# Graph attention with a layer norm on one core: the last two tiles' deviations found in one piece of code

## The chip, the cores and the metric

The kernel runs on one core of a Trainium2 chip. The metric is the device time of one execution in microseconds (us); lower is better. A core has TensorE (PE: matrix products), VectorE (DVE), ScalarE (ACT), GpSimd (POOL) and SyncE (SP, which only issues transfers here). Each has its own queue of instructions, worked off in order; queues meet only through semaphores.

## The reference, cut to what matters

For each of 4096 rows a local attention over the neighbours that `adj` lists (about 1% of 4096), one global and one own score; the result is compared with the masked input, added to `x`, and each row is layer-normalised over its 256 values:

```python
local_scores = jnp.where(adj_matrix, lQ @ lK.T * scale, -1e9)
...
res = le / denom @ lV + ge / denom * gV + ee / denom * eV
x_recon = jnp.maximum(res, masked_x)
...
y = x + x_recon
m = jnp.mean(y, axis=-1, keepdims=True)
v = jnp.var(y, axis=-1, keepdims=True)
return (y - m) / jnp.sqrt(v + 1e-05)
```

## The kernel before

The 4096 rows are 32 tiles of 128 rows (`TILES`), one row to a partition. VectorE first packs the adjacency into words and decodes lists of at most 320 neighbours outside the own tile (`pack`, `decode`, `compact`, `masks`, `select`); GpSimd gathers the listed rows by indirect transfers. Then a hand-written software pipeline runs over the tiles. Each engine has a loop over `n`, and in turn `n` it does the early steps of tile n + 1 to n + 3, the products of tile n, and the end of tile n - 1.

The end of tile t goes over four engines. TensorE multiplies the weights with the values (L897, L900; semaphore `Op`). VectorE's `epilogue(t)` makes `rden` (L662), `acc` (L664, waits for `Op`), `acc2` (L668), `y` and its sum (L675), and `mean` (L678). ScalarE takes the sum of squared deviations, `squares`/`square` (L487). Then the inverse deviation is found: for tiles 0 to 29 GpSimd's `inverse_deviation` does it (L335, L339, L341; semaphore `pw`). For the last two tiles (`LAST = 2`) VectorE's own `inverse_deviation` does it with an integer first guess and three Newton steps: `ve` (L684), two steps for `guess` (L686, L688), three times `root` (L695, L697), `rstd` (L701) and `shift` (L702), eleven instructions, each of which but the last waits for the one before it (semaphores `newton` and `root`). ScalarE normalises, `o_t = y * rstd + shift` (L503, semaphore `norm`), and SP stores 128 KB (L287). `y`, `mean`, `square`, `rstd`, `shift` and `o_t` have two buffers each, by the parity of t; `guess` and `root` have one.

Behind its loop VectorE makes the verdict, whether any list was too long or any row without a neighbour: two reductions (L733, L735), two small steps (L737, L739). TensorE sums it over the partitions (L929), and VectorE writes it as an integer to `general_i` (L741). SP, behind its last store, waits until both output semaphores have counted all 32 stores (L289). Then the block ends. All five engines meet at a barrier, whose rows in the profile have line 931. In the next block each engine loads `general_i` into a register (`value_load`) and, where it isn't zero, runs a slow general version of the kernel in its place. It is zero for these inputs. A last barrier (line 59) ends the program.

Of the kernel before, what the change touches and what calls it, by code (L numbers as in the profile page):

```python
# [5 lines left out]
F32 = mybir.dt.float32  # L6
F16 = mybir.dt.float16
I32 = mybir.dt.int32
# [48 lines left out]
def build(nc, x, adj, masked_x, Wlq, Wlk, Wlv, blv, Wgq, Wgk, Wgv, bgv, Wes, Wev, bev, out):  # L57
    ctx = ExitStack()
    with ctx:
# [93 lines left out]
        stats = [sb(f"stats{i}", [P, 6]) for i in range(2)]  # L153
        mv = [sb(f"mv{i}", [P, 2]) for i in range(2)]
        ve = [sb(f"ve{i}", [P, 1]) for i in range(2)]
        guess = sb("guess", [P, 2], I32)
        root = sb("root", [P, 6])
        ysum = [sb(f"ysum{i}", [P, 1]) for i in range(2)]
        mean = [sb(f"mean{i}", [P, 1]) for i in range(2)]
        square = [sb(f"square{i}", [P, 1]) for i in range(2)]  # L160
# [54 lines left out]
        @block.sync  # L215
        def _(sp):
            def load_pair(p):
                b, _ = adj_slot(p)
                if adj_earlier(p) is not None:
                    sp.wait_ge(s("or1"), adj_earlier(p) + 1)  # L220
                sp.dma_start(adj_b[b], adj[bass.ts(p, 2 * P), :].rearrange("(j p) n -> p j n", p=P)).then_inc(s(f"adj{b}"), 16)

            def load_x(i):
                a, b = PIECES[i]
                sp.dma_start(held[:, a:b, :], rows(x)[:, a:b, :]).then_inc(s(f"x{i}"), 16)

            def x_in_table(i):
                a = slice(i * N // 4, (i + 1) * N // 4)
                sp.dma_start(table[a, 0:D], x[a, :]).then_inc(s("table_x"), 16)

            def masked_in(t):
                if t >= ROWS:
                    sp.wait_ge(s("masked"), t - ROWS + 1)
                sp.dma_start(m_row[t % ROWS][:, :], masked_x[bass.ts(t, P), :]).then_inc(s(f"m{t % ROWS}"), 16)

            def mask_in(t):
                if t >= ROWS:
                    sp.wait_ge(s("bias"), 2 * (t - ROWS + 1))
                sp.dma_start(mask_own[t % ROWS][:, :], adj[bass.ts(t, P), bass.ts(t, P)]).then_inc(s(f"own{t % ROWS}"), 16)

            def own_in(t):
                if t >= RINGS:
                    sp.wait_ge(s("y"), t - RINGS + 1)
                sp.dma_start(x_own[:, t % RINGS, :], x[bass.ts(t, P), :]).then_inc(s(f"xown{t % RINGS}"), 16)

            load_x(0)
            load_x(1)
            load_pair(0)
            load_pair(1)
            load_x(2)  # L250
            load_pair(2)
            load_pair(3)
            load_x(3)
            for t in range(3):
                masked_in(t)
            for t in range(ROWS):
                mask_in(t)
            load_pair(4)
            x_in_table(0)
            x_in_table(1)  # L260
            load_pair(5)
            x_in_table(2)
            x_in_table(3)
            for t in range(3):
                own_in(t)
            for t in range(3, 6):
                masked_in(t)

            sp.wait_ge(s("v_out"), 16 * HALVES)
            load_pair(6)  # L270
            load_pair(7)

            for n in range(TILES + 2):
                if tile(n + 3):
                    own_in(n + 3)
                if tile(n + 6):
                    masked_in(n + 6)
                if tile(n + 8):
                    mask_in(n + 8)
                if n in (1, 2, 5, 6, 8, 9):  # L280
                    load_pair({1: 8, 2: 9, 5: 10, 6: 11, 8: 12, 9: 13}[n])
                if n in (14, 15):
                    load_pair(n)
                if tile(n - 1):
                    t = n - 1
                    sp.wait_ge(s("norm"), t + 1)
                    sp.dma_start(out[bass.ts(t, P), :], o_t[t % 2][:, :]).then_inc(s(f"out{t % 2}"), 16)  # L287
            for b in range(2):
                sp.wait_ge(s(f"out{b}"), 8 * TILES)  # L289

        @block.gpsimd
        def _(pool):
# [80 lines left out]
        def _(act):  # L373
# [93 lines left out]
            for n in range(-2, TILES + 1):  # L467
# [15 lines left out]
                if tile(n - 1):  # L483

                    t = n - 1
                    act.wait_ge(s("mean"), t + 1)
                    a_.activation(squares[:, :], y[t % 2][:, :], ACT.Square, scale=-1.0, bias=mean[t % 2][:, :],  # L487
                                  accum_out=square[t % 2][:, :]).then_inc(s("square"), 1)
                if tile(n + 1):
# [2 lines left out]
                    act.wait_ge(s("E"), t + 1)  # L492
                    a_.activation(SE[t % 3][:, 0:DEN], SE[t % 3][:, 0:DEN], ACT.Exp, scale=-1.0, bias=negm_all[:, t, :],  # L493
                                  accum_out=SE[t % 3][:, DEN:DEN + 1]).then_inc(s("exp"), 1)
                if tile(n - 1):
                    t = n - 1
                    if t < TILES - LAST:
                        act.wait_ge(s("pw"), 3 * t + 3)
                    else:
                        act.wait_ge(s("newton"), 8 * (t - TILES + LAST) + 8)  # L500
                    if t >= 2:
                        act.wait_ge(s(f"out{t % 2}"), 16 * (t // 2))
                    a_.activation(o_t[t % 2][:, :], y[t % 2][:, :], ACT.Identity, scale=rstd[t % 2][:, :],  # L503
                                  bias=shift[t % 2][:, :]).then_inc(s("norm"), 1)
# [11 lines left out]
        def _(dve):  # L516
# [142 lines left out]
            def epilogue(t):  # L659
# [11 lines left out]
                if t >= 2:  # L671
                    dve.wait_ge(s("norm"), t - 1)
                if t >= 2:
                    dve.wait_ge(s("pw" if t < TILES - LAST + 2 else "newton"), 3 * (t - 1) if t < TILES - LAST + 2 else 8)
                v_.tensor_tensor_reduce(out=y[b][:, :], in0=acc2[b][:, :], in1=x_own[:, t % RINGS, :], scale=1.0, scalar=0.0,  # L675
                                        op0=ALU.add, op1=ALU.add, accum_out=ysum[b][:, :]).then_inc(s("y"), 1)
                dve.wait_ge(s("y"), t + 1)
                v_.tensor_scalar(mean[b][:, :], ysum[b][:, :], 1.0 / D, None, ALU.mult).then_inc(s("mean"), 1)  # L678

            def inverse_deviation(t):  # L680

                b, k = t % 2, 8 * (t - TILES + LAST)
                dve.wait_ge(s("square"), t + 1)
                v_.tensor_scalar(ve[b][:, :], square[b][:, :], 1.0 / D, EPS, ALU.mult, ALU.add).then_inc(s("newton"), 1)  # L684
                dve.wait_ge(s("newton"), k + 1)
                v_.tensor_scalar(guess[:, 0:1], ve[b][:, :].bitcast(I32), 1, None, ALU.logical_shift_right).then_inc(s("newton"), 1)  # L686
                dve.wait_ge(s("newton"), k + 2)
                v_.tensor_scalar(guess[:, 1:2], guess[:, 0:1], -1.0, float(GUESS), ALU.mult, ALU.add).then_inc(s("newton"), 1)  # L688
                r = guess[:, 1:2].bitcast(F32)
                for i, c in enumerate((-3.0, -12.0, -768.0)):  # L690
                    if i:
                        dve.wait_ge(s("root"), 3 * (t - TILES + LAST) + i)
                    else:
                        dve.wait_ge(s("newton"), k + 3)
                    v_.scalar_tensor_tensor(root[:, 3 + i:4 + i], r, ve[b][:, :], r, ALU.mult, ALU.mult).then_inc(s("newton"), 1)  # L695
                    dve.wait_ge(s("newton"), k + 4 + i)
                    v_.scalar_tensor_tensor(root[:, i:i + 1], root[:, 3 + i:4 + i], c, r, ALU.add, ALU.mult).then_inc(s("root"), 1)  # L697
                    r = root[:, i:i + 1]
                dve.wait_ge(s("root"), 3 * (t - TILES + LAST) + 3)
                dve.wait_ge(s("norm"), t - 1)  # L700
                v_.tensor_scalar(rstd[b][:, :], r, -1.0 / 8192.0, None, ALU.mult).then_inc(s("newton"), 1)  # L701
                v_.tensor_scalar(shift[b][:, :], r, mean[b][:, :], 1.0 / 8192.0, ALU.mult, ALU.mult).then_inc(s("newton"), 1)  # L702

            for p in range(4):
                pack(p)
# [9 lines left out]
            for n in range(-1, TILES + 1):  # L715
                if tile(n - 1):
                    epilogue(n - 1)
                if tile(n - 1) and n - 1 >= TILES - LAST:
                    inverse_deviation(n - 1)
                if tile(n + 1):  # L720
                    scores(n + 1)
                if n in PACKS:
                    pack(PACKS[n])
                if n in (1, 9, 17):
                    decode(1 + n // 8)
                elif n in (2, 10, 18):
                    compact(1 + n // 8)
                elif n in (3, 11, 19):
                    masks(1 + n // 8)
                elif n in (4, 12, 20):  # L730
                    select(1 + n // 8)
# [5 lines left out]
            v_.tensor_scalar(verdict[:, 2:3], verdict[:, 1:2], -SURE, verdict[:, 0:1], ALU.add, ALU.max).then_inc(s("verdict"), 1)  # L737
            dve.wait_ge(s("verdict"), 3)
            v_.tensor_scalar(verdict[:, 3:4], verdict[:, 2:3], 0.0, None, ALU.is_gt).then_inc(s("verdict"), 1)  # L739
            dve.wait_ge(s("verdictp"), 1)  # L740
            v_.tensor_copy(general_i[:, :], bank[7][:, 0:1]).then_inc(s("verdict"), 1)  # L741

# [202 lines left out]
        @gblock.sync  # L945
        def _(sp):
            general = sp.value_load(general_i[0:1, 0:1], min_val=0, max_val=P)
            with sp.If(general != 0):
                for b, a in ((blv_g, blv), (bev_g, bev), (bgv_g, bgv)):
                    sp.dma_start(b, a.rearrange("(a n) -> a n", a=1).broadcast_to([P, D])).then_inc(s("g_w"), 16)  # L950
# [177 lines left out]
```

## Time and profile before

| | |
|---|---|
| median of 3 runs | 304.84 us (304.66 to 305.42) |
| profiled execution, own time | 306.07 us |
| its span, first to last instruction | 304.2 us |
| PE busy | 271.3 us, 89% of the span |
| DVE busy | 195.4 us, 64% |
| ACT busy | 172.6 us, 57% |
| POOL busy | 161.8 us, 53% |

The profile is of one execution. Its span leaves out 1.87 us (306.07 - 304.2) that lie around it. Busy time counts no register, branch, semaphore or transfer-issuing instructions, so the end of the program, which consists of these, shows up in no share; it is read from the sequencers' rows (names with a q, as SPq).

### The profile page before, as it was taken

The numbers are of one execution on the slowest core, as the hardware profiler recorded it, in microseconds if no ns is written. First come the engines' busy times: TensorE is split into PE (matmuls) and PEld (weight loads), VectorE is DVE, ScalarE is ACT, GpSimd is POOL, SyncE is SP. The second block draws the span as 40 slices with busy tenths as digits, with TensorE's granted clock in tenths as the row PEclk, the third lists the DMA queues.
The fourth block names the chain that finished last, engine by engine and source line by source line (L and its number), as shares of the span: only waits on it lengthen the run. The fifth ranks groups of instructions, "written<-read, shape, count | busy, mean of one in ns | idle before, by whom it ended". The sixth has DMA issues, their size and how long they took to land. (4 is left out here: it accounts for less than half of the span.)

```text
span 304.2 us, 5712 instructions
## 1 busy us (share of the span) xinstructions
PE 271.3 (89%) x1628; PEld 232.4 (76%) x1628; DVE 195.4 (64%) x704; ACT 172.6 (57%) x481; POOL 161.8 (53%) x214
## 2 busy tenths in 40 slices
PE   2947999989997999799999999999999999999950
PEld 2836898768785888587788877788888888888830
DVE  0599536800999699558898678799885433444373
ACT  2505462444647654655767566666766767767631
POOL 6000000847787554768776488875665666565110
PEclk9995999996999999799999999999999999999995
DMA  7999999969269742985895348875644565544000
GB/s 248 388 397 348 357 364 389 361 215 331 79 175 325 284 142 77 309 292 145 277 312 166 110 136 245 287 216 170 185 146 140 152 177 180 167 127 134 25 18 34
DMA packets 44468, 65.65 MB, mean 216 GB/s; under 512 B 8851, under 2 KB 35222, under 8 KB 44438
## 3 DMA queue, kind: packets, MB, share of 16 engines
q1 hardware_dynamic: 31104, 38.28, 37.8%
q0 software_dynamic: 6800, 20.98, 22.9%
q10 hardware_dynamic: 6534, 6.03, 6.0%
q8 instruction: 13, 0.21, 0.3%
q14 instruction: 17, 0.14, 0.1%
HBM read 56.89 MB, written 12.58 MB: 228 GB/s over the span
## 5 line engine op out<-in xcount | busy, mean ns | idle before, releaser
L328 POOL DMA_INDIRECT vals<-table,idx_all x87 | 94.6, 1088 | 41.7 <-issue 28.1
L653 DVE CUSTOM_DVE_ANT_0 SE<-bank,bias 128x448 f32<-128x448 f32 x32 | 20.0, 624 | 55.7 <-PE bank L879 53.9
L900 PE MATMUL bank<-vals,PT 128*128 128x256 f32 x192 | 47.7, 385 | 0.0
L879 PE MATMUL bank<-xTl,TT 128*128 128x320 f32 x128 | 40.4, 438 | 5.0 <-ACT xTl L511 5.0
L900 PEld LDWEIGHTS bank<-vals,PT 128*128 128x128 f32 x192 | 37.4, 195 | 5.3
L503 ACT ACTIVATE o_t<-y,shift,rstd 128x256 f32<-128x256 f32 x32 | 19.2, 599 | 35.5 <-POOL shift L341 31.0
L349 POOL DMA_INDIRECT vals<-in_x,idx_all x9 | 11.0, 1221 | 49.4 <-issue 49.4
L763 PE MATMUL bank<-wlv,xT_all 128*128 128x256 f32 x128 | 31.6, 403 | 5.2 <-ACT held L395 5.2
L787 PE MATMUL bank<-mT,A 128*128 128x128 f32 x256 | 35.0, 281 | 1.1 <-ACT mT L409 1.1
L925 PE MATMUL bank<-wevx,mT 128*128 128x259 f32 x128 | 34.2, 390 | 0.0
L787 PEld LDWEIGHTS bank<-mT,A 128*128 128x128 f32 x256 | 31.9, 196 | 1.7 <-ACT mT L409 1.7
L763 PEld LDWEIGHTS bank<-wlv,xT_all 128*128 128x128 f32 x128 | 25.6, 206 | 9.1 <-issue 5.6
L879 PEld LDWEIGHTS bank<-xTl,TT 128*128 128x128 f32 x128 | 21.8, 191 | 11.2 <-ACT xTl L511 6.2
L472 ACT COPY PT<-bank 128x512 f32<-128x512 f32 x32 | 18.9, 591 | 18.8 <-PE bank L867 18.7
L914 PE MATMUL bank<-ident,vals 128*128 128x128 f32 x192 | 26.9, 277 | 0.9 <-DMA vals<-table,idx_all 0.9
L914 PEld LDWEIGHTS bank<-ident,vals 128*128 128x128 f32 x192 | 23.5, 144 | 4.5 <-DMA vals<-table,idx_all 1.3
L493 ACT ACTIVATE SE<-SE,negm_all 128x450 f32<-128x450 f32 x32 | 21.5, 672 | 8.9 <-DVE negm_all L657 8.6
L511 ACT COPY xTl<-bank 128x320 f32<-128x320 f32 x64 | 23.5, 417 | 4.3 <-PE bank L914 4.3
L925 PEld LDWEIGHTS bank<-wevx,mT 128*128 128x128 f32 x128 | 22.5, 196 | 1.9
L395 ACT COPY held<-bank 128x512 f32<-128x512 f32 x16 | 9.4, 587 | 25.3 <-PE bank L763 16.3
L335 POOL TENSOR_SCALAR ve<-square 128x1 f32<-128x1 f32 x30 | 9.7, 322 | 24.2 <-ACT squares L487 23.6
L897 PE MATMUL bank<-held,PT 128*128 128x256 f32 x64 | 20.5, 403 | 2.2 <-DVE acc L664 1.4
(136 smaller groups left out, 509.2 us busy)
## 6 DMA issues: line engine op xcount, KB each, us to landing
adj_area<-in_adj SPq DMA_DIRECT2D x14, 1024.0 KB, 8.3
m_row<-in_L_gnn_masked_x SPq DMA_DIRECT2D x32, 128.0 KB, 4.7
table<-held ACTq DMA_DIRECT2D x16, 256.0 KB
table<-in_x SPq DMA_DIRECT2D x4, 1024.0 KB, 16.6
x_own<-in_x SPq DMA_DIRECT2D x32, 128.0 KB, 3.8
out_rows<-o_t SPq DMA_DIRECT2D x32, 128.0 KB, 1.7
held<-in_x SPq DMA_DIRECT2D x2, 1024.0 KB, 10.2
vals<-in_adj SPq DMA_DIRECT2D x2, 1024.0 KB, 15.6
```

Of the source, the lines that this page charges most:

```text
L328: g_.indirect_dma_start(out=into, out_offset=None, in_=table, in_offset=bass.IndirectOffsetOnAxis(ap=idx_all[0:FILL[c], t, c:c + 1], axis= ...
L493: a_.activation(SE[t % 3][:, 0:DEN], SE[t % 3][:, 0:DEN], ACT.Exp, scale=-1.0, bias=negm_all[:, t, :], accum_out=SE[t % 3][:, DEN:DEN + 1] ...
L503: a_.activation(o_t[t % 2][:, :], y[t % 2][:, :], ACT.Identity, scale=rstd[t % 2][:, :], bias=shift[t % 2][:, :]).then_inc(s("norm"), 1)
L511: a_.copy(xTl[t % 2][:, h, :], bank[h][:, 0:LISTED]).then_inc(s("xl"), 1)
L653: v_.tensor_tensor_reduce(out=Et[:, 0:KEYS], in0=bank[2][:, 0:KEYS], in1=bias[t % 3][:, 0:KEYS], scale=1.0, scalar=3.0e38, op0=ALU.add, op ...
L763: last = t_.matmul(bank[4 + i % 2][:, j * D:(j + 1) * D], xT_all[:, h, t * P:(t + 1) * P], wlv[:, h, :], start=(h == 0), stop=(h == H - 1))
L787: last = t_.matmul(bank[6][:, o * P:(o + 1) * P], A[:, h, o * P:(o + 1) * P], mT[t % 3][:, h, :], start=(h == 0), stop=(h == H - 1))
L879: last = t_.matmul(bank[2][:, P:KEYS], TT[t % 3][:, h * P:(h + 1) * P], xTl[t % 2][:, h, :], start=(h == 0), stop=(h == H - 1))
L897: t_.matmul(bank[4][:, 0:D], PT[n % 2][:, 0, :], held[:, n, :], start=True, stop=False)
L900: last = t_.matmul(bank[4][:, 0:D], PT[n % 2][:, c + 1, :], v, start=False, stop=(c == LC - 1))
L914: last = t_.transpose(bank[h][:, c * P:(c + 1) * P], rows_in, ident[:, :])
L925: last = t_.matmul(bank[5][:, 0:D + 3], mT[t % 3][:, h, :], wevx[:, h, :], start=(h == 0), stop=(h == H - 1))
```

## The change

VectorE's `inverse_deviation`, called once for tile 30 and once for tile 31, becomes `last_deviations`, called once. It waits for `square` of tile 31 (and so of tile 30 too) and does both tiles' steps in turn, tile 31's (buffer 1) first at each step. `guess`, `root`, `newton` and `root`'s semaphore exist twice for that. It stands behind `epilogue(31)` and behind the verdict's four steps, and ahead of the write of `general_i`. At its end VectorE itself normalises tile 30 (`norm_v`); ScalarE no longer does, and normalises tile 31 only. SP waits for `norm_v` ahead of the store of tile 30, and its wait for all stores moves from the end of the first block into the second one, behind SP's `value_load`.

```diff
-        guess = sb("guess", [P, 2], I32)
-        root = sb("root", [P, 6])
+        guess = [sb(f"guess{i}", [P, 2], I32) for i in range(2)]
+        root = [sb(f"root{i}", [P, 6]) for i in range(2)]
...
                 if tile(n - 1):
                     t = n - 1
-                    sp.wait_ge(s("norm"), t + 1)
+                    if t == TILES - 2:
+                        sp.wait_ge(s("norm_v"), 1)
+                    else:
+                        sp.wait_ge(s("norm"), min(t + 1, TILES - 1))
                     sp.dma_start(out[bass.ts(t, P), :], o_t[t % 2][:, :]).then_inc(s(f"out{t % 2}"), 16)
-            for b in range(2):
-                sp.wait_ge(s(f"out{b}"), 8 * TILES)
...
                     act.wait_ge(s("mean"), t + 1)
+                    if n == TILES:
+                        act.wait_ge(s("square"), t)
...
-                if tile(n - 1):
+                if tile(n - 1) and n - 1 != TILES - 2:
                     t = n - 1
                     if t < TILES - LAST:
                         act.wait_ge(s("pw"), 3 * t + 3)
                     else:
-                        act.wait_ge(s("newton"), 8 * (t - TILES + LAST) + 8)
+                        act.wait_ge(s("newton1"), 8)
...
-            def inverse_deviation(t):
...
+            def last_deviations():
+                both = (1, 0)
+                dve.wait_ge(s("square"), TILES)
+                for b in both:
+                    v_.tensor_scalar(ve[b][:, :], square[b][:, :], 1.0 / D, EPS, ALU.mult, ALU.add).then_inc(s(f"newton{b}"), 1)
+                for b in both:
+                    dve.wait_ge(s(f"newton{b}"), 1)
+                    v_.tensor_scalar(guess[b][:, 0:1], ve[b][:, :].bitcast(I32), 1, None, ALU.logical_shift_right).then_inc(s(f"newton{b}"), 1)
+                for b in both:
+                    dve.wait_ge(s(f"newton{b}"), 2)
+                    v_.tensor_scalar(guess[b][:, 1:2], guess[b][:, 0:1], -1.0, float(GUESS), ALU.mult, ALU.add).then_inc(s(f"newton{b}"), 1)
                 for i, c in enumerate((-3.0, -12.0, -768.0)):
...
+                dve.wait_ge(s("norm"), TILES - 2)
+                for b in both:
+                    r = root[b][:, 2:3]
+                    dve.wait_ge(s(f"root{b}"), 3)
+                    v_.tensor_scalar(rstd[b][:, :], r, -1.0 / 8192.0, None, ALU.mult).then_inc(s(f"newton{b}"), 1)
+                    v_.tensor_scalar(shift[b][:, :], r, mean[b][:, :], 1.0 / 8192.0, ALU.mult, ALU.mult).then_inc(s(f"newton{b}"), 1)
+
+                dve.wait_ge(s("newton0"), 8)
+                dve.wait_ge(s("out0"), 16 * (TILES // 2 - 1))
+                v_.tensor_scalar(o_t[0][:, :], y[0][:, :], rstd[0][:, :], shift[0][:, :], ALU.mult, ALU.add).then_inc(s("norm_v"), 1)
...
                 if tile(n - 1):
                     epilogue(n - 1)
-                if tile(n - 1) and n - 1 >= TILES - LAST:
-                    inverse_deviation(n - 1)
...
             v_.tensor_scalar(verdict[:, 3:4], verdict[:, 2:3], 0.0, None, ALU.is_gt).then_inc(s("verdict"), 1)
+            last_deviations()
             dve.wait_ge(s("verdictp"), 1)
             v_.tensor_copy(general_i[:, :], bank[7][:, 0:1]).then_inc(s("verdict"), 1)
...
             general = sp.value_load(general_i[0:1, 0:1], min_val=0, max_val=P)
+            for b in range(2):
+                sp.wait_ge(s(f"out{b}"), 8 * TILES)
             with sp.If(general != 0):
```

What moves is shown by the engines' order of instructions; a number at the end of a name is its buffer, 0 for tile 30 and 1 for tile 31. Ahead of tile 31's epilogue VectorE's queue holds, before the change, the end of tile 30's Newton steps:

```order
L697 SCALAR_TENSOR_TENSOR root<-root 128x1 [waits s_newton]
L701 TENSOR_SCALAR rstd0<-root 128x1 [waits s_norm,s_root]
L702 TENSOR_SCALAR shift0<-root,mean0 128x1
L662 RECIPROCAL rden1<-SE1 128x1 [waits s_exp]
L664 SCALAR_TENSOR_TENSOR acc<-SE1,bank4 128x256 [waits s_Op]
L668 SCALAR_TENSOR_TENSOR acc21<-acc,rden1,m_row7 128x256 [waits s_m7,s_rden,s_acc]
```

Now tile 31's epilogue follows tile 30's `mean` directly:

```order
L681 TENSOR_SCALAR mean0<-ysum0 128x1 [waits s_y]
L665 RECIPROCAL rden1<-SE1 128x1 [waits s_exp]
L667 SCALAR_TENSOR_TENSOR acc<-SE1,bank4 128x256 [waits s_Op]
L671 SCALAR_TENSOR_TENSOR acc21<-acc,rden1,m_row7 128x256 [waits s_m7,s_rden,s_acc]
L678 ISA y1,ysum1<-acc21,x_own 128x256 [waits s_norm,s_pw,s_xown3,s_masked]
L678 ISA ysum1 128x1
```

The eleven instructions of tile 30 no longer stand between the two epilogues. The end of VectorE's queue before the change:

```order
L701 TENSOR_SCALAR rstd1<-root 128x1 [waits s_norm,s_root]
L702 TENSOR_SCALAR shift1<-root,mean1 128x1
L733 TENSOR_REDUCE verdict<-bad_all 128x1
L735 TENSOR_REDUCE verdict<-negm_all 128x1 [waits s_negm]
L737 TENSOR_SCALAR verdict<-verdict 128x1 [waits s_verdict]
L739 TENSOR_SCALAR verdict<-verdict 128x1 [waits s_verdict]
L741 CAST general_i<-bank7 128x1 [waits s_verdictp]
```

And now, first from tile 31's `mean` on, then the last six of the block:

```order
L681 TENSOR_SCALAR mean1<-ysum1 128x1 [waits s_y]
L746 TENSOR_REDUCE verdict<-bad_all 128x1
L748 TENSOR_REDUCE verdict<-negm_all 128x1 [waits s_negm]
L750 TENSOR_SCALAR verdict<-verdict 128x1 [waits s_verdict]
L752 TENSOR_SCALAR verdict<-verdict 128x1 [waits s_verdict]
L689 TENSOR_SCALAR ve1<-square1 128x1 [waits s_square]
L689 TENSOR_SCALAR ve0<-square0 128x1
L692 TENSOR_SCALAR guess1<-ve1 128x1 [waits s_newton1]
L692 TENSOR_SCALAR guess0<-ve0 128x1 [waits s_newton0]
```

```order
L712 TENSOR_SCALAR rstd1<-root1 128x1 [waits s_root1,s_norm]
L713 TENSOR_SCALAR shift1<-root1,mean1 128x1
L712 TENSOR_SCALAR rstd0<-root0 128x1 [waits s_root0]
L713 TENSOR_SCALAR shift0<-root0,mean0 128x1
L717 TENSOR_SCALAR o_t0<-y0,rstd0,shift0 128x256 [waits s_out0,s_newton0]
L755 CAST general_i<-bank7 128x1 [waits s_verdictp]
```

The verdict's four steps moved ahead of the deviations, and a normalisation of 128 x 256 values was added ahead of the write of `general_i`. On ScalarE only tile 30's normalisation went; `squares` of tile 31 now follows `squares` of tile 30. SP's queue at the end of the first block and the start of the second, before:

```order
L287 DMA out_rows<-o_t0 128x256 [waits s_norm]
L287 DMA out_rows<-o_t1 128x256 [waits s_norm]
L287 DMA out_rows<-o_t0 128x256 [waits s_norm]
L287 DMA out_rows<-o_t1 128x256 [waits s_norm]
L931 UNCONDITIONAL_BRANCH [waits s_out1,s_out0]
L945 UNCONDITIONAL_BRANCH [waits barrier_Pool_Activation_PE_DVE_SP_release]
L947 TENSOR_LOAD general_i
L947 ISA x2
L948 COMPARE_AND_BRANCH
```

And now:

```order
L290 DMA out_rows<-o_t1 128x256 [waits s_norm]
L290 DMA out_rows<-o_t0 128x256 [waits s_norm_v]
L290 DMA out_rows<-o_t1 128x256 [waits s_norm]
L945 UNCONDITIONAL_BRANCH
L959 UNCONDITIONAL_BRANCH [waits barrier_Pool_Activation_PE_DVE_SP_release]
L961 TENSOR_LOAD general_i
L961 ISA x2
L964 COMPARE_AND_BRANCH [waits s_out1,s_out0]
```

The wait for the stores (`s_out1`, `s_out0`) moved from the branch that leaves the first block, ahead of the barrier, to the branch on the verdict, behind the barrier and behind the load.

## Rows read from the trace of the kernel before

**Rows 1.** The page's first line.

```profile
span 304.2 us, 5712 instructions
```

**Rows 2.** The chain that ended last: start us, us, what.

```profile
300.88 0.16 DVE general_i L741
```

**Rows 3.** Timeline, end of the run: start us, us, engine, line, operation [idle before].

```profile
290.61 0.48 DVE L664 SCALAR_TENSOR_TENSOR acc<-SE,bank 128x256 f32<-128x256 f32 x1 [0.63 <-PE bank L900]
...
292.12 0.15 DVE L678 TENSOR_SCALAR mean<-ysum 128x1 f32<-128x1 f32 x1
...
292.63 1.46 PE L900 MATMUL bank<-vals,PT 128*128 128x256 f32 x6
...
294.92 0.20 DVE L702 TENSOR_SCALAR shift<-root,mean 128x1 f32<-128x1 f32 x1
...
295.11 0.46 DVE L664 SCALAR_TENSOR_TENSOR acc<-SE,bank 128x256 f32<-128x256 f32 x1
295.16 0.60 ACT L503 ACTIVATE o_t<-y,shift,rstd 128x256 f32<-128x256 f32 x1 [2.25 <-DVE shift L702]
...
295.78 4.80 SPq L287 DMA_DIRECT2D out_rows<-o_t  x2
...
296.59 0.15 DVE L678 TENSOR_SCALAR mean<-ysum 128x1 f32<-128x1 f32 x1
...
297.41 0.15 DVE L684 TENSOR_SCALAR ve<-square 128x1 f32<-128x1 f32 x1 [0.67 <-ACT squares L487]
...
298.87 0.22 DVE L695 SCALAR_TENSOR_TENSOR root<-root,ve 128x1 f32<-128x1 f32 x1
...
299.32 0.15 DVE L701 TENSOR_SCALAR rstd<-root 128x1 f32<-128x1 f32 x1
299.39 0.20 DVE L702 TENSOR_SCALAR shift<-root,mean 128x1 f32<-128x1 f32 x1
299.51 0.16 DVE L733 TENSOR_REDUCE verdict<-bad_all 128x1 f32<-128x12 f32 x1
...
299.63 0.60 ACT L503 ACTIVATE o_t<-y,shift,rstd 128x256 f32<-128x256 f32 x1 [2.25 <-DVE shift L702]
...
300.04 0.15 DVE L739 TENSOR_SCALAR verdict<-verdict 128x1 f32<-128x1 f32 x1
```

**Rows 4.** Timeline of VectorE, a stretch of decode (us).

```profile
206.69 0.23 DVE L557 TENSOR_SCALAR word_i<-topi 128x128 int32<-128x128 int32 x1
206.83 0.22 DVE L558 TENSOR_SCALAR place<-topi 128x128 int32<-128x128 int32 x1
206.97 0.22 DVE L560 TENSOR_SCALAR bits<-word_i 128x128 f32<-128x128 int32 x1
```

**Rows 5.** Groups by form, VectorE: busy us, mean ns | idle us.

```profile
L611 DVE TENSOR_SCALAR near<-place_row,off,end 128x320 f16<-128x320 f16 x32 | 9.1, 357 | 0.0
...
L571 DVE TENSOR_SCALAR kv<-bits 128x256 f32<-128x256 f32 x4 | 1.1, 284 | 0.0
```

**Rows 6.** Timeline of SP's DMA issues (us).

```profile
267.69 0.34 SPq L287 DMA_DIRECT2D out_rows<-o_t  x1
268.10 0.41 SPq L244 DMA_DIRECT2D x_own<-in_x  x1
```

**Rows 7.** The output stores of L287, all 32.

```profile
DMA to landing us min/median/max: 1.7/1.7/8.0
```

**Rows 8.** Sequencer instructions by line: duration ns min/median/max, start us.

```profile
L289 SPq EVENT_SEMAPHORE  x1: 17/17/17, 302.0 to 302.0; - x1
L931 POOLq DRAIN  x1: 8995/8995/8995, 289.7 to 289.7; - x1
L931 SPq DRAIN  x1: 7/7/7, 302.2 to 302.2; - x1
L1006 DVEq TENSOR_LOAD <-general_i x1: 547/547/547, 302.5 to 302.5; - x1
L59 DVEq DRAIN  x1: 65/65/65, 304.0 to 304.0; - x1
```

More of the change, by code:

```diff
@@ L673, in epilogue @@
                 if t >= 2:
-                    dve.wait_ge(s("pw" if t < TILES - LAST + 2 else "newton"), 3 * (t - 1) if t < TILES - LAST + 2 else 8)
+                    dve.wait_ge(s("pw"), 3 * (t - 1))
                 v_.tensor_tensor_reduce(out=y[b][:, :], in0=acc2[b][:, :], in1=x_own[:, t % RINGS, :], scale=1.0, scalar=0.0,
@@ L678, in epilogue @@
                 v_.tensor_scalar(mean[b][:, :], ysum[b][:, :], 1.0 / D, None, ALU.mult).then_inc(s("mean"), 1)
-            def inverse_deviation(t):
[L682 to L689, printed above, removed]
-                for i, c in enumerate((-3.0, -12.0, -768.0)):
[L691 to L702, printed above, removed]
@@ new lines, in last_deviations @@
+            def last_deviations():
[9 more added lines that the diff above has]
+                    v_.tensor_scalar(guess[b][:, 1:2], guess[b][:, 0:1], -1.0, float(GUESS), ALU.mult, ALU.add).then_inc(s(f"newton{b}"), 1)
+                for i, c in enumerate((-3.0, -12.0, -768.0)):
+                    for b in both:
+                        r = root[b][:, i - 1:i] if i else guess[b][:, 1:2].bitcast(F32)
+                        if i:
+                            dve.wait_ge(s(f"root{b}"), i)
+                        else:
+                            dve.wait_ge(s(f"newton{b}"), 3)
+                        v_.scalar_tensor_tensor(root[b][:, 3 + i:4 + i], r, ve[b][:, :], r, ALU.mult, ALU.mult).then_inc(s(f"newton{b}"), 1)
+                    for b in both:
+                        r = root[b][:, i - 1:i] if i else guess[b][:, 1:2].bitcast(F32)
+                        dve.wait_ge(s(f"newton{b}"), 4 + i)
+                        v_.scalar_tensor_tensor(root[b][:, i:i + 1], root[b][:, 3 + i:4 + i], c, r, ALU.add, ALU.mult).then_inc(s(f"root{b}"), 1)
+                dve.wait_ge(s("norm"), TILES - 2)
+                for b in both:
+                    r = root[b][:, 2:3]
[5 more added lines that the diff above has]
+                v_.tensor_scalar(o_t[0][:, :], y[0][:, :], rstd[0][:, :], shift[0][:, :], ALU.mult, ALU.add).then_inc(s("norm_v"), 1)
```

## The prediction

> **What bounds the kernel now.** I first looked at where the span ends. The chain of work that ended last stops at VectorE's write of `general_i`, 300.88 to 301.04 us [rows 2], but the span is 304.2 us long [rows 1]. The last 3.2 us are in no busy share, so I read the sequencers' rows [rows 8]. SP sees its last store landed at 302.0, reaches the barrier at 302.2 as the last of the five engines, VectorE loads the verdict from 302.5, reaches the last barrier at 304.0, and the program ends at 304.2. From SP's arrival to the end is a fixed 2.05 us (304.25 - 302.2).
>
> Then the timeline of the end [rows 3], read backwards. SP's last store is issued as ScalarE's normalisation ends (299.63 + 0.60 = 300.23) and is over at 295.78 + 4.80 = 300.58, so the issue of 0.33 us began at 300.25. It takes 1.7 us to land [rows 7], which gives 301.95. The normalisation waited 2.25 us for VectorE's `shift`, the end of a chain of small dependent steps that began with `ve` at 297.41. That chain waited for the sum of squares, this for `mean` of tile 31 (296.59), this for `acc` of tile 31 (L664, 295.11). And here is slack: TensorE's product for tile 31 had ended at 292.63 + 1.46 = 294.09, and `acc` of tile 30 had started just as its own product ended, with an idle wait for PE in front of it. Tile 31's `acc` was held up for 1.0 us by tile 30's Newton steps, which stood ahead of it in VectorE's queue until 295.12.
>
> Up to tile 30's `mean` at 292.12 the order of every engine's work is as before, so the first 292 us should not change, and everything is decided in the last 12.
>
> **Tile 31's epilogue, earlier by 0.98 us.** The eleven instructions of tile 30 leave the gap between the epilogues. `acc` starts with the end of the product, 294.1. From `acc` to `mean` tile 30 took 292.12 - 290.61 = 1.51 us, so `mean` comes at 295.61 instead of 296.59. From `mean` to `ve` is 0.82 (297.41 - 296.59), through ScalarE's squares, whose engine is idle then. `ve` of tile 31 could start at 296.43.
>
> **The verdict's four steps, at nothing.** VectorE sat idle for 0.67 us ahead of `ve`, waiting for the squares. The steps took from 299.51 to 300.04 + 0.15 = 300.19, which is 0.68. They can start 0.07 after `mean` has started, as independent small steps follow each other at that pace (299.32 to 299.39): 295.68 to 296.36. That is ahead of 296.43 by 0.07. Without this cover they would cost their 0.68, and they did cost that before, but only on VectorE, not on the path, since the store was on its way. TensorE's sum of the verdict then also runs early and hidden.
>
> **Two Newton chains in turn, at next to nothing for tile 31.** The first chain needs 299.39 - 297.41 = 1.98 us from `ve` to `shift`. Nine of its steps wait for the one before: 0.15 to 0.22 of work and 0.04 until the next can start, some 0.19 to 0.25 apart. A small independent step can start 0.07 behind another, 0.12 behind one with an operand by pointer (299.39 to 299.51). So tile 30's step fits between two of tile 31's. That a step which waits for one still under way loses nothing when another lies between is shown in decode: L560 needs L557, L558 lies between, and the three start 0.14 apart although each takes 0.22 [rows 4]. `shift` of tile 31 starts at 296.43 + 1.98 = 298.41. ScalarE's normalisation follows 0.24 later as before (299.39 to 299.63) and runs from 298.65 to 299.25.
>
> **The end of tile 30 on VectorE.** `rstd` of tile 30 follows that `shift` by 0.12, its `shift` by 0.07 more, and takes 0.20: done at 298.80. The normalisation waits for it and starts at 298.84. The trace has no such instruction. The nearest are a single-source step on 128x256 f32 without pointers at 0.28, and one on 128x320 f16 with two pointers at 0.36 [rows 5]; the far bound is ScalarE's 0.60 for the same work. I take 0.34, nearer to the rows of the same engine: done at 299.18. Nothing waits behind it but `general_i`, whose 0.16 and VectorE's arrival at the barrier are over before 299.6.
>
> **The stores and the barrier.** Store 30 used to leave at 295.78. Now it leaves at 299.20 and, being first in SP's queue, holds back store 31, whose data is ready at 299.25. SP's next issue starts 0.41 behind a store's, and takes 0.41 [rows 6]: store 31 starts at 299.61, and SP is free at 300.02. It no longer waits there for the landing. With the 0.2 us from being free to the barrier (302.0 to 302.2, rows 8) it arrives at 300.2, and the others have arrived: ScalarE at 299.3, TensorE by 297.2, VectorE by 299.6, and GpSimd, whose barrier instruction began at 289.7 and lasted 9.0 us, at 298.7. Its old cover of 3.5 us shrinks to 1.5.
>
> **The end.** The barrier comes 2.0 us earlier, and the 2.05 us behind it stay: 302.3. SP must still see the stores land, at 299.61 + 1.7 = 301.3, perhaps 301.4 with the other store in front. From that to the end costs SP 0.2 to the barrier and 0.25 behind it (304.0 to 304.25), so a landing counts only after 301.85. The landing lies beside the load of the verdict.
>
> **The sum.** Against this execution: -1.95 us (span 304.25 to 302.3; its own time 306.07 to 304.1). The profiled execution stands 1.23 above the median, and the difference is taken over: 304.84 - 1.95 = **302.9 us**, -0.64%. The size of the normalisation moves this by -0.05 to +0.26, one to one. A change of less than 0.3% (0.9 us) could not be told from none.
>
> **Rivals.**
>
> *VectorE doesn't overlap the two chains.* If each of the 22 small steps began only when the one before had ended, they would take 2 x 1.9 = 3.8 us (eleven steps of 0.15 to 0.22), tile 30's normalisation would start near 300.4 instead of 298.84, and the end would be at 303.8: 304.4 us, no change. Against it: the small steps 0.07 apart [rows 3] and the starts 0.14 apart in decode [rows 4]. Chance 0.07. The Trainium skill, page "VectorE: DVE Perf Modes", section "The DRAIN you can't avoid", states the rule behind this: "the next op does not start until the 8-stage pipe empties", whatever the semaphores, so that only the count of operations matters. By that rule the interleaving buys nothing and the time would be 304.4; by the rows it is 302.9. For steps of this size this trace disagrees.
>
> *SP's arrival waits for its stores all the same.* No row shows SP entering a barrier with a store under way; at 302.2 all had landed, and its barrier instruction took 7 ns. GpSimd's took 9.0 us, so such an instruction can wait for something. If SP's waited for the landing at 301.4, it would end at 301.55, and the program 2.05 later at 303.6: 304.2 us, no change by the bound. Chance 0.09.
>
> *Two stores on top of each other (slower).* The stores took 1.7 us at least and in the median, but 8.0 at most [rows 7], among other transfers. If the second takes over 2.2 us (301.85 - 299.61), the end moves with it; over 5.1 us (landing at 304.7) the kernel is slower than before by 0.3%. At 8.0 it ends 3.8 later than now: 308.7 us. Against it: no other transfer runs then, and the two start 0.41 apart. Chance 0.02 for slower, 0.03 for a gain that shrinks to within 0.3%.
>
> *The gain is there, but the body moves.* The three runs of before spread over 0.76 us. A shift of the loop by 1 us would hide it: 0.03 for no change, 0.02 for slower.
>
> **How the numbers follow.** The forecast holds 0.74, with a range of its own from 302.4 to 303.5 (the normalisation's bounds, and 0.3 for the spread of a median). The two larger rivals reach to 304.4. Taking in the barrier's (304.2) leaves less than 2 in 10 out: 302.4 to 304.3. Faster 0.74; the same 0.07 + 0.09 + 0.03 + 0.03 = 0.22; slower 0.04.
>
> **What would show it.** In the profile after: `acc` of tile 31 at 294.1; the verdict's steps over before 296.4 and `ve` at once behind the squares; `shift` of tile 31 near 298.4; tile 30's normalisation of 0.3 to 0.4 us near 298.8; the last store issued near 299.6; SP's barrier instruction at 300.2, ahead of the landing; VectorE's last one near 302.0. The forecast is wrong if the Newton steps are more than 0.3 apart, if SP's barrier instruction starts or lasts beyond 301, or if GpSimd's ends later than 300.2.

## The result, and the profile after

| | before | after |
|---|---|---|
| median of 16 runs each, us | 304.93 (302.62 to 311.04) | 301.56 (300.08 to 304.64) |
| profiled execution, own time, us | 306.07 | 301.33 |
| its span, us | 304.2 | 299.6 |

The ratio is 0.9901, with a 95% interval from 0.9873 to 0.9929: faster by 3.0 us, between 2.2 and 3.9. Ratio and interval leave out the slow runs, which are over 1.5% above the fastest of their kernel (two of before, one of after), so the ratio is not the quotient of the two medians. The forecast was 302.9 us with a range from 302.4 to 304.3. The direction was right, the size too small, and 301.56 lies below the range.

Where the time went is seen when the run is cut at the start of tile 30's `mean`, up to which the order of work is the same in both kernels. Call what is ahead of that the body, and what is behind it the tail. VectorE's timeline after the change (start us, us, engine, line, operation, and in brackets the idle time before):

```profile
289.30 0.15 DVE L681 TENSOR_SCALAR mean<-ysum 128x1 f32<-128x1 f32 x1
...
291.31 0.48 DVE L667 SCALAR_TENSOR_TENSOR acc<-SE,bank 128x256 f32<-128x256 f32 x1 [1.79 <-PE bank L914]
...
292.82 0.15 DVE L681 TENSOR_SCALAR mean<-ysum 128x1 f32<-128x1 f32 x1
292.89 0.15 DVE L746 TENSOR_REDUCE verdict<-bad_all 128x1 f32<-128x12 f32 x1
292.96 0.18 DVE L748 TENSOR_REDUCE verdict<-negm_all 128x1 f32<-128x32 f32 x1
...
293.42 0.15 DVE L752 TENSOR_SCALAR verdict<-verdict 128x1 f32<-128x1 f32 x1
293.64 0.21 DVE L689 TENSOR_SCALAR ve<-square 128x1 f32<-128x1 f32 x2
...
294.20 0.35 DVE L703 SCALAR_TENSOR_TENSOR root<-guess,ve 128x1 f32<-128x1 f32 x2
...
295.63 0.15 DVE L712 TENSOR_SCALAR rstd<-root 128x1 f32<-128x1 f32 x1
295.70 0.20 DVE L713 TENSOR_SCALAR shift<-root,mean 128x1 f32<-128x1 f32 x1
295.82 0.14 DVE L712 TENSOR_SCALAR rstd<-root 128x1 f32<-128x1 f32 x1
295.88 0.20 DVE L713 TENSOR_SCALAR shift<-root,mean 128x1 f32<-128x1 f32 x1
296.13 0.41 DVE L717 TENSOR_SCALAR o_t<-y,rstd,shift 128x256 f32<-128x256 f32 x1
296.45 0.15 DVE L755 CAST general_i<-bank 128x1 int32<-128x1 f32 x1
```

The body took 289.30 us instead of 292.12, and the tail 299.61 - 289.30 = 10.31 us instead of 12.13. So in this pair of profiles the tail gave 1.82 us and the body 2.82, though nothing was changed in it. Of the tail I had forecast 1.95.

ScalarE, TensorE and SP in the same stretch, from their timelines:

```profile
293.00 0.51 ACT L490 ACTIVATE squares<-y,mean 128x256 f32<-128x256 f32 x1 [2.92 <-DVE mean L681]
293.42 0.19 ACT L490 ACTIVATION_READ_ACCUMULATOR squares<-y,mean 128x1 f32 x1
295.94 0.60 ACT L506 ACTIVATE o_t<-y,shift,rstd 128x256 f32<-128x256 f32 x1 [2.34 <-DVE shift L713]
...
289.82 1.46 PE L914 MATMUL bank<-vals,PT 128*128 128x256 f32 x6
293.63 0.38 PE L943 MATMUL bank<-verdict,ones 128*128 128x1 f32 x2 [2.35 <-DVE verdict L752]
...
296.56 0.81 SPq L290 DMA_DIRECT2D out_rows<-o_t  x2
```

And the sequencers' instructions at the barrier and at the program's end, by line (duration ns min/median/max, start us), with the time of the stores' landing:

```profile
L945 POOLq DRAIN  x1: 8997/8997/8997, 286.9 to 286.9; - x1
...
L945 DVEq DRAIN  x1: 516/516/516, 296.1 to 296.1; - x1
L945 SPq DRAIN  x1: 122/122/122, 297.4 to 297.4; - x1
...
L963 SPq EVENT_SEMAPHORE  x1: 17/17/17, 298.8 to 298.8; - x1
...
L59 SPq DRAIN  x1: 7/7/7, 299.0 to 299.0; - x1
...
L59 DVEq DRAIN  x1: 65/65/65, 299.3 to 299.3; - x1
...
DMA to landing us min/median/max: 1.7/1.7/6.3
```

SP's wait for the stores, from the waits view (us in total, times, longest us):

```profile
SPq L963 <- DMA out_rows<-o_t: 0.2, 1, 0.2
```

Counted from the start of tile 30's `mean`, the forecast's steps against the rows, in us:

| step | before | forecast | after |
|---|---|---|---|
| `acc` of tile 31 | 2.99 | 1.98 | 2.01 |
| `mean` of tile 31 | 4.47 | 3.49 | 3.52 |
| `ve` of tile 31 | 5.29 | 4.31 | 4.34 |
| `shift` of tile 31 | 7.27 | 6.29 | 6.40 |
| tile 30's normalisation on VectorE, start | | 6.72 | 6.83 |
| last store issued | 8.14 | 7.49 | 7.64 |
| SP's barrier instruction, start | 10.07 | 8.1 | 8.13 |
| end | 12.13 | 10.2 | 10.31 |

### The profile page after: what moved, and what is told of

Read it like the earlier page. It is cut to its first block and busy times, and to the rows that moved or that the text cites. A ratio compares the mean times of both kernels' runs of the same rounds, so it can differ in the third digit from the quotient of the medians.

```text
span 299.6 us, 5711 instructions
## 1 busy us (share of the span) xinstructions
PE 269.5 (90%) x1628; PEld 230.6 (77%) x1628; DVE 194.8 (65%) x705; ACT 171.7 (57%) x480; POOL 161.1 (54%) x214
## 5 line engine op out<-in xcount | busy, mean ns | idle before, releaser
L914 PE MATMUL bank<-vals,PT 128*128 128x256 f32 x192 | 46.7, 379 | 0.0
L914 PEld LDWEIGHTS bank<-vals,PT 128*128 128x128 f32 x192 | 36.5, 190 | 5.0
L777 PE MATMUL bank<-wlv,xT_all 128*128 128x256 f32 x128 | 32.9, 416 | 5.4 <-ACT held L396 5.4
L506 ACT ACTIVATE o_t<-y,shift,rstd 128x256 f32<-128x256 f32 x31 | 18.6, 599 | 31.3 <-POOL shift L342 29.0
L777 PEld LDWEIGHTS bank<-wlv,xT_all 128*128 128x128 f32 x128 | 26.3, 211 | 9.6 <-issue 5.7
```

The costliest lines, as they stand in the source:

```text
L777: last = t_.matmul(bank[4 + i % 2][:, j * D:(j + 1) * D], xT_all[:, h, t * P:(t + 1) * P], wlv[:, h, :], start=(h == 0), stop=(h == H - 1))
L914: last = t_.matmul(bank[4][:, 0:D], PT[n % 2][:, c + 1, :], v, start=False, stop=(c == LC - 1))
```

## The experiments

In what follows a kernel's tail is taken from its own profile, and the ratio, where there is one, from timed runs against the kernel before on the same chip. The tail was the same to 0.01 us in each repeated kernel, so for the tail one profile is enough; for the body it is not.

### The same kernels again

> The kernel before once more, under another name. 'Tail' below is the time from the start of tile 30's mean on VectorE to the end of the span, 12.13 us in the profile of before and 10.31 in that of after; 'body' is all ahead of it, 292.12 us before and 289.30 after. Theory 1 (chance): the change shortens only the tail, by 1.8 us, and the rest of the measured 3.0 us is the scatter of the body from execution to execution: the body here differs from 292.12 by 1 us or more as easily as not, the tail is 12.1, the ratio lies between 0.995 and 1.005. Theory 2 (the change moves the body too): the body of this kernel stays within 0.5 us of 292.1.

> The changed kernel once more. Theory 1 (chance in the body): tail 10.3 us again, body anywhere between 288 and 295 us, ratio near 0.994 (1.8 of 305). Theory 2 (the change moves the body): tail 10.3 us, body near 289.3 again, ratio near 0.990.

> The changed kernel a third time, for the body. Theory 1 (chance): ratio between 0.990 and 0.998, centred on 0.994; tail 10.3 us; body 289.5 to 290.5 if TensorE's granted clock stays up near 126 us, 292 to 293 if it halves there. Theory 2 (the change moves the body): ratio near 0.990.

Measured:

| kernel | body | tail | ratio to before (95%) |
|---|---|---|---|
| before, its profile | 292.12 | 12.13 | |
| before again | 289.94 | 12.13 | 1.0009 (0.9968 to 1.0049) |
| after, its profile | 289.30 | 10.31 | 0.9901 (0.9873 to 0.9929) |
| after again | 289.87 | 10.31 | 0.9943 (0.9906 to 0.9979) |
| after a third time | 292.42 | 10.32 | 0.9950 (0.9918 to 0.9982) |

The start of tile 30's `mean` in the profile of before again:

```profile
289.94 0.15 DVE L678 TENSOR_SCALAR mean<-ysum 128x1 f32<-128x1 f32 x1
```

and of the changed kernel's third:

```profile
292.42 0.15 DVE L681 TENSOR_SCALAR mean<-ysum 128x1 f32<-128x1 f32 x1
```

The kernel before had a body as short as the changed one's, and the changed one had a body as long as that of before. Over all thirteen profiles, those with VectorE's deviations tile by tile had bodies of 292.12, 289.94, 292.08 and 289.19 us, those with new code for the end on VectorE 289.30, 289.87, 292.42, 292.96, 290.07, 291.60, 292.18, 289.70 and 289.46: the means are 290.8 both. With a scatter of some 1.4 us in each group, such a comparison would miss a difference of less than about 1.9 us (an estimate from these thirteen numbers). The body lies anywhere from 289.2 to 293.0 us in either group. Theory 1 (chance) holds, and theory 2, which wanted one body to each kernel, falls.

One source of the scatter is seen. The windows view of before, two stretches (busy us of PE, PEld, DVE, ACT and POOL, then PEclk, the share of TensorE's full clock that was granted, then the DMA share and GB/s):

```profile
122.00:125.50 3.50, 1.59 (x9) 1.16 (x9) 2.72 (x11) 2.34 (x7) 2.58 (x4) 1.00 1.00 334
124.00:131.00 7.00, 6.55 (x29) 5.49 (x30) 3.28 (x13) 4.88 (x15) 4.45 (x7) 0.76 0.95 287
```

and of before again:

```profile
122.00:125.50 3.50, 1.58 (x9) 1.05 (x8) 2.39 (x10) 2.71 (x8) 2.58 (x4) 1.00 0.99 348
124.00:131.00 7.00, 6.92 (x42) 6.04 (x43) 3.06 (x12) 5.48 (x17) 5.61 (x8) 1.00 0.96 278
```

In the second stretch of before the granted clock was 0.76 on average, part of it at the lower of the two levels (1.2 GHz in place of 2.4); in before again it was 1.00. Just ahead, from 122.0 to 125.5 us, TensorE had been idle for more than half of the time, and nearly alike in both (busy 1.59 us and 1.58), so its busy time there does not tell why the clock fell in only one. TensorE then got through 29 matmuls in place of 42, and between the `mean` of tile 5 and that of tile 6 passed 6.06 us in place of 4.37. The two executions are of the same program, and ahead of this stretch they were 0.37 us apart. Three of the thirteen profiles have this low stretch: before, SP's wait moved alone and the wait put back, with bodies of 292.1, 292.1 and 293.0 us. The low clock is not the only source, and there my expectation for the third run of the changed kernel missed: its profile has PEclk 1.00 in this stretch and still a body of 292.42; against before again 1.5 us of that were lost between the `mean` of tile 0 and that of tile 3. What decides between these cases was not found.

### SP's wait moved alone

```diff
@@ first block, SP @@
-            for b in range(2):
-                sp.wait_ge(s(f"out{b}"), 8 * TILES)
@@ second block, SP @@
             general = sp.value_load(general_i[0:1, 0:1], min_val=0, max_val=P)
+            for b in range(2):
+                sp.wait_ge(s(f"out{b}"), 8 * TILES)
```

> Only SP's wait for the stores is moved behind the load of the verdict; VectorE keeps its two separate deviations. The last engine at the first barrier should then be VectorE, with the write of general_i (its work ends at 301.04 in the profile of before, and SP arrives at 302.19): tail shorter by 1.1 us, 11.0. The wait falls to the landing at 301.95, before SP's branch. If SP's barrier instruction waited for its stores in flight, the tail would stay at 12.1. Theory 2 on the body has no reason to move it here, as SP's queue is changed only at its end: 292.

Measured: tail 11.03 us, ratio 0.9957 (0.9925 to 0.9989). SP's last four stores, whose issues end at 285.97 + 14.58 = 300.55, and the last arrivals at the barrier:

```profile
285.97 14.58 SPq L287 DMA_DIRECT2D out_rows<-o_t  x4
...
L929 SPq DRAIN  x1: 124/124/124, 300.6 to 300.6; - x1
L929 DVEq DRAIN  x1: 195/195/195, 300.9 to 300.9; - x1
```

SP's barrier instruction started at 300.6, as soon as the last store was issued, and lasted 0.12 us, while a store takes 1.7 to land. So it did not wait for the store. VectorE's came last, at 300.9, held by the write of `general_i`. So the moved wait is worth 1.1 us by itself.

### The wait put back, the rest of the change kept

```diff
                     sp.dma_start(out[bass.ts(t, P), :], o_t[t % 2][:, :]).then_inc(s(f"out{t % 2}"), 16)
+            for b in range(2):
+                sp.wait_ge(s(f"out{b}"), 8 * TILES)
...
             general = sp.value_load(general_i[0:1, 0:1], min_val=0, max_val=P)
-            for b in range(2):
-                sp.wait_ge(s(f"out{b}"), 8 * TILES)
```

> The changed kernel with SP's wait put back ahead of the barrier; VectorE's part stays. The last store is issued at 296.94 in the profile of after and lands 1.7 later at 298.64, and 2.30 behind a landing the program ends: 300.94, a tail of 11.65 us, shorter than before by 0.5. Theory 2 would add to that the 2.8 us of the body if VectorE's part (new tiles, new semaphores) brings it: body near 289.3; theory 1 lets it lie anywhere.

Measured: tail 11.75 us where 11.65 was expected, ratio 0.9996 (0.9965 to 1.0027), body 292.96, so no short body came with VectorE's part. SP's barrier instruction:

```profile
L947 SPq DRAIN  x1: 7/7/7, 302.6 to 302.6; - x1
```

The last store was issued 0.50 us earlier than in before, counted from `mean` (7.64 against 8.14), but landed 1.79 us later and not 1.68, as another store had left just ahead of it. That is the 0.1 us by which the expectation missed. VectorE's part alone is worth 0.38 us of tail. With the wait's 1.10 that makes 1.48 and not 1.82: the remaining 0.34 comes only from both together. With the wait moved alone, VectorE's old order holds the barrier; with VectorE's new order alone, the landing does.

### The two chains one behind the other

```diff
-                both = (1, 0)
                 dve.wait_ge(s("square"), TILES)
-                for b in both:
+                for b in (1, 0):
                     v_.tensor_scalar(ve[b][:, :], ...
-                for b in both:
                     dve.wait_ge(s(f"newton{b}"), 1)
                     v_.tensor_scalar(guess[b][:, 0:1], ...
-                for b in both:
                     dve.wait_ge(s(f"newton{b}"), 2)
...
```

and so on to `shift`: all eleven steps of tile 31, then all eleven of tile 30.

> The changed kernel, but VectorE does all eleven steps of tile 31 and then all eleven of tile 30, instead of in turn. If VectorE overlaps independent small steps (forecast), tile 31's shift keeps its place, and tile 30's normalisation starts about 1.9 us later (298.05 on the clock of the profile of after instead of 296.13): SP is free 1.9 us later, tail 12.2 us instead of 10.31. If each instruction waited for the one before to leave the pipe (rival), the order would not matter and the tail would stay at 10.3.

Measured: tail 12.28 us. The two `shift` and the normalisation:

```profile
296.46 0.20 DVE L706 TENSOR_SCALAR shift<-root,mean 128x1 f32<-128x1 f32 x1
...
298.63 0.20 DVE L706 TENSOR_SCALAR shift<-root,mean 128x1 f32<-128x1 f32 x1
298.87 0.41 DVE L710 TENSOR_SCALAR o_t<-y,rstd,shift 128x256 f32<-128x256 f32 x1
```

The second `shift` comes 2.17 us behind the first; in the changed kernel it came 0.18 behind. With the same 22 instructions the tail is 1.97 us longer, as each step now waits for its own predecessor with nothing in between. The rival that VectorE doesn't overlap them is refuted: the second chain costs nearly nothing only because it fills the first one's waits.

### The verdict behind the deviations

```diff
+            last_deviations()
             v_.reduce_max(verdict[:, 0:1], ...)
...
             v_.tensor_scalar(verdict[:, 3:4], ...)
-            last_deviations()
             dve.wait_ge(s("verdictp"), 1)
```

> The changed kernel with the verdict's four steps behind the deviations and tile 30's normalisation, ahead of the write of general_i. In the changed kernel they lie in the wait for the squares and cost nothing. Here: four steps (0.68 us) start near 296.45 on the clock of the profile of after, TensorE's sum 0.6, the write 0.16 and the way to the barrier: VectorE arrives near 298.1, behind SP's 297.55: tail longer by 0.5 to 0.6, 10.9 us. If the barrier had slack the tail would stay at 10.3.

Measured: tail 10.80 us, 0.49 more. VectorE waited again for TensorE's sum and was the last at the barrier:

```profile
300.12 0.16 DVE L755 CAST general_i<-bank 128x1 int32<-128x1 f32 x1 [0.68 <-PE bank L943]
```

### The last store from ScalarE's queue

```diff
@@ first block, SP @@
-                    else:
-                        sp.wait_ge(s("norm"), min(t + 1, TILES - 1))
-                    sp.dma_start(out[bass.ts(t, P), :], ...
+                    elif t < TILES - 2:
+                        sp.wait_ge(s("norm"), t + 1)
+                    if t < TILES - 1:
+                        sp.dma_start(out[bass.ts(t, P), :], ...
@@ first block, ScalarE, behind its normalisation @@
+                    if t == TILES - 1:
+                        act.wait_ge(s("norm"), TILES - 1)
+                        act.dma_start(out[bass.ts(t, P), :], o_t[1][:, :]).then_inc(s("out1"), 16)
```

> The changed kernel, but ScalarE issues the store of tile 31 from its own queue, beside SP's store of tile 30. In the profile of after SP's two issues stand one behind the other (0.38 apart, the second 0.43 long), and SP is the last at the barrier. Here SP is free at 296.90 and ScalarE at about 296.57 + 0.35 = 296.92: barrier 0.45 to 0.5 us earlier, tail 9.8 to 9.9. If the descriptor work of both queues is serialised (rival), tail 10.3. Body by chance, with or without the 2 us of a half-clock stretch near 126 us.

Measured: tail 10.03 us, ratio 0.9935 (0.9902 to 0.9967): 0.28 less than the changed kernel, where 0.4 to 0.5 was expected. The barrier came 0.42 us earlier, counted from `mean`, so the two queues' issues did not stand one behind the other; but all engines' loads of the verdict behind it took longer. SP's and VectorE's in this kernel:

```profile
L965 SPq TENSOR_LOAD <-general_i x1: 692/692/692, 300.2 to 300.2; - x1
L1026 DVEq TENSOR_LOAD <-general_i x1: 680/680/680, 300.3 to 300.3; - x1
```

In the changed kernel, where the stores are further ahead:

```profile
L961 SPq TENSOR_LOAD <-general_i x1: 472/472/472, 297.8 to 297.8; - x1
L1022 DVEq TENSOR_LOAD <-general_i x1: 549/549/549, 297.8 to 297.8; - x1
```

VectorE reaches the last barrier last in both kernels, so its load is the one that counts: 0.13 us longer, about what is missing between 0.42 and 0.28. SP's grew by 0.22 without being on the path. It was seen in one profile; that the two stores under way caused it is likely but was not tested apart.

### GpSimd finds tile 30's deviation

```diff
-LAST = 2
+LAST = 1
```

with the verdict ahead of tile 31's deviation and SP's wait behind the load, as in the change.

> GpSimd finds tile 30's deviation as it does for the tiles before, ScalarE normalises it, VectorE does tile 31's alone; verdict in front and SP's wait behind the load as in the change. GpSimd's barrier instruction lasted 9.00 us behind its last work in both profiles. If it is a fixed time behind GpSimd's last instruction (theory), that instruction ends near 291.3 on the clock of after, the barrier can't come before 300.05, and the tail is 12.8 us although everything else is ready 0.5 earlier. If the 9 us end with something else in the program, tail near 9.8.

Measured: tail 12.81 us. GpSimd's last instruction, and the barrier instructions of GpSimd and SP:

```profile
290.98 0.26 POOL L339 TENSOR_SCALAR shift<-mean,rstd 128x1 f32<-128x1 f32 x1
...
L928 POOLq DRAIN  x1: 8995/8995/8995, 290.9 to 290.9; - x1
...
L928 SPq DRAIN  x1: 124/124/124, 296.8 to 296.8; - x1
```

SP was there at 296.8. GpSimd's instruction began at 290.9 and ended 9.0 us later, at 299.9, and the end follows it by 2.1 us. In all profiles this instruction starts 0.06 us ahead of GpSimd's last one and lasts 8.995 or 8.997 us; here it moved with that last one. In the changed kernel it ended at 286.9 + 9.0 = 295.9, 6.6 us behind tile 30's `mean`, as the forecast had it (298.7 - 292.1). This is a reason for the last tiles' deviations to be on VectorE, and a limit that is 1.6 us away from the changed kernel's barrier. What GpSimd does in the 9.0 us no run shows.

### Tile 30's steps in VectorE's wait

VectorE is idle for 1.79 us ahead of tile 31's `acc` (row above). Six of tile 30's steps go there, two between the instructions of tile 31's epilogue, three among the verdict's. ScalarE normalises both tiles again, tile 30 behind the squares of tile 31, and tile 30's store leaves early.

```diff
+            early = steps(TILES - 2)
+            for f in early[:6]:
+                f()
+            epilogue(TILES - 1, early[6:8])
             v_.reduce_max(verdict[:, 0:1], ...)
...
-            last_deviations()
+            early[10]()
+            for f in steps(TILES - 1):
+                f()
```

> Tile 30's Newton steps on VectorE start in its wait for the product of tile 31 (289.45 to 291.31 on the clock of the profile of after): six ahead of tile 31's acc, the rest one by one between tile 31's epilogue and the verdict's steps; ScalarE normalises tile 30 behind the squares of tile 31, and its store leaves near 294.3, alone. Then tile 31's chain as in the change. SP issues only one store at the end: free 0.45 to 0.5 us earlier, tail 9.8 to 9.9. If the interleaved steps delay tile 31's epilogue (rival), each costs 0.07 to 0.12, up to 0.6 in all, and the tail stays at 10.3.

> As early_30, and tile 31's normalisation is shared: ScalarE the first 96 columns, VectorE the other 160. ScalarE's 256 columns took 0.60 and VectorE's 0.41 in the profile of after; if both have a fixed part of about 0.2 to 0.35, the halves take 0.3 to 0.4 and the last store is issued 0.2 us earlier than in early_30: tail 9.6 to 9.7. If ScalarE's fixed part is larger, no gain: 9.8.

Measured: early 30 has a tail of 9.77 us, ratio 0.9900 (0.9861 to 0.9939); with the normalisation shared 9.63 us, ratio 0.9939 (0.9908 to 0.9970). SP's and VectorE's rows of the first:

```profile
289.70 0.15 DVE L683 TENSOR_SCALAR mean<-ysum 128x1 f32<-128x1 f32 x1
...
293.24 0.15 DVE L683 TENSOR_SCALAR mean<-ysum 128x1 f32<-128x1 f32 x1
...
294.78 2.46 SPq L287 DMA_DIRECT2D out_rows<-o_t  x2
```

VectorE's share of the normalisation in the second:

```profile
296.03 0.36 DVE L772 TENSOR_SCALAR o_t<-y,rstd,shift 128x160 f32<-128x160 f32 x1
```

Tile 31's `mean` comes 3.54 us behind tile 30's, against 3.52: the steps slipped in cost 0.02. Both have a shorter tail than the changed kernel, by 0.54 and 0.68 us. The timed ratios rank the two neither against each other nor against the changed kernel (0.9943 and 0.9950 in its second and third set): all these intervals overlap, since the body's scatter is larger than these differences. In the shared version VectorE took 0.36 us for 160 columns, against 0.41 for 256, so most of it is a fixed part.

## Why the forecast was right about the end and wrong about the whole

- **What bounds the end.** Right. The path named there is the one that moved, step by step as in the table above.
- **Tile 31's epilogue, 0.98 us earlier.** Right: 0.98 at `acc`, 0.95 at `mean`.
- **The verdict at nothing.** Right. It ran from 292.89 to 293.57, and `ve` started at 293.64, 0.03 behind the squares' end at 293.42 + 0.19. The run with the verdict behind shows the 0.49 us that it costs uncovered.
- **The second chain at next to nothing.** Right, with 0.08 us more between `ve` and `shift` than forecast (2.06 and not 1.98). By the sentence that the forecast quotes from the Trainium skill's page "VectorE: DVE Perf Modes", section "The DRAIN you can't avoid", the order of the chains could not matter, and it made 1.97 us. The forecast left out how that paragraph goes on: "A next op that is not held starts earlier" (held back, that is, until the ones before have finished). The steps here did start earlier, 0.07 us apart though each took 0.15, so the trace disagrees with the sentence quoted and agrees with the one left out.
- **Tile 30's normalisation.** Mis-sized: 0.41 us and not 0.34. With 0.03 from the epilogue and the 0.08 above it put tile 30's store 0.18 us later than forecast.
- **From the stores to the end.** Three small misses nearly cancel. The second issue came 0.38 and not 0.41 behind the first. SP reached the barrier 0.49 us behind that issue's start and not 0.61. And the end came 2.18 and not 2.05 us behind the start of SP's barrier instruction, which lasted 0.12 us in place of 0.007. With the rounding of the forecast's end (302.27 to 302.3) that leaves the 0.13 us by which the tail fell short; that these misses cancelled is luck.
- **SP's arrival without the landing.** Right, with little to spare. SP came last to the barrier again, at 297.4, when VectorE's instruction had ended (296.1 + 0.5) and the last store was still under way. It then loaded the verdict and still waited 0.2 us for the landing, at 298.8, some 1.8 us behind the issue. It reached the last barrier at 299.0, and VectorE at 299.3, so a landing up to 0.3 us later would have cost nothing.
- **The sum.** "The first 292 us should not change" is the step that failed, and with it the range. The body differed by 2.82 us between the two profiles, and by 2 to 3 us between executions of one kernel (292.12 and 289.94; 289.30 and 292.42). I had seen three runs of before 0.76 us apart, allowed 0.3 for the spread of a median, and gave a moving body 0.05, only to the bad side. The runs of before that the ratio counts spread over 4.0 us (302.62 to 306.66).
- **How much of the 3.0 us is the change.** The tail's 1.82 us are a ratio of 0.9940. The three sets of timed runs gave 0.9901, 0.9943 and 0.9950, on average 0.9931. The first lies below by more than its interval, the other two agree; their medians, 302.51 and 303.32 us, lie inside the forecast's range. So where the number fell was a matter of the draw, in the range or out of it, and the range was too narrow for either. The seven timed sets of kernels with the new VectorE code lie between 0.0039 below and 0.0021 above what their tails alone give, on average 0.0002 below, which is under 0.1 us. So the change is worth 1.8 us. Why the first set gained 1.2 us more was not found: a draw of the bodies is the likely reason, though a rare one by that set's own interval, and a systematic share of the body of up to some 0.6 us (an estimate from the scatter of the seven) is not excluded.

What would have given a better range was in reach: the windows view of before shows the granted clock at 0.76 in one stretch, in the middle of the loop, and such a stretch need not come again.

## What to carry to other kernels

Cut two profiles at the last point up to which their order is the same, and judge an edit of the end by what lies behind it; the ratio of whole runs adds the scatter of everything ahead. Two chains of eleven small dependent steps on VectorE cost little more than one when they were written in turn (0.08 us), and two when they were written one behind the other, and a wait of an engine is where the next steps belong. At a program's end look at the sequencers' rows: who comes last to a barrier is worth as much as any busy engine, and a wait for stores can stand behind work that every engine has to do anyway.

## What the runs showed of the hardware

- GpSimd's instruction at the block's end started with its last work and lasted 9.0 us in every profile (8995 to 8997 ns), so GpSimd's last work set a floor for the barrier.
- SP's barrier instruction took 7 ns with all stores landed and 122 to 124 ns with a store under way; it did not wait the 1.7 us for the landing.
- A store of 128 KB landed 1.68 to 1.69 us after the start of its issue when none had left just ahead of it (before and five other profiles), and 1.79 to 1.80 with another 0.38 us ahead (after and five others).
- Two small VectorE steps of two chains lie 0.07 us apart, 0.13 with an operand by pointer (294.20 and 0.35 for two of 0.22), though each takes 0.15 to 0.22.
- The same program had TensorE at half its clock for part of a stretch near 126 us in one execution and not in another (mean granted clock 0.76 and 1.00 over 7 us). With it, the way from one tile's `mean` to the next took 1.7 us longer.
